# The order in which h's parts, the norms' row and the store of o are made in a pipelined graph kernel

**Profiler page.** How to read it: one execution, slowest core, us unless ns; L and a number is a source line. 1 busy time by engine, 2 the same in 40 slices (tenths; PEclk the granted TensorE clock), 3 DMA queues, 4 the chain that set the end, 5 groups by cost and what they waited for, 6 DMA issues and landing times.

```text
span 1083.8 us, 17182 instructions
## 1 busy us (share of the span) xinstructions
PE 988.0 (91%) x5788; PEld 580.2 (54%) x5788; DVE 774.5 (71%) x2326; ACT 632.9 (58%) x1243; POOL 430.1 (40%) x375
## 2 busy tenths in 40 slices
PE   8999899898979989799898989989899898999996
PEld 5658456463555636456463555636456463554663
DVE  5886986776777767676776777667676776776556
ACT  2776565745557665565746556665565755565523
POOL 0424353524425443453524435443443524435211
PEclk9999999899999989999899999989899998999999
DMA  7010514416051151704316051251603316041321
GB/s 252 1 39 7 142 20 111 94 40 165 21 132 54 65 141 41 164 3 112 93 40 165 21 153 33 69 136 40 165 2 121 84 40 166 21 127 20 88 59 40
DMA packets 121617, 89.14 MB, mean 82 GB/s; under 512 B 96685, under 2 KB 97593, under 8 KB 119737
## 3 DMA queue, kind: packets, MB, share of 16 engines
q1 hardware_dynamic: 120736, 87.84, 30.5%
q10 hardware_dynamic: 792, 0.20, 0.1%
HBM read 47.45 MB, written 16.98 MB: 59 GB/s over the span
## 4 chain that ended last, share of the span: by engine, by line
PE 54%; SPq 10%; DVE 10%; ACT 7%; issue 7%; DMA 6%; POOL 5%; DVEq 0%; ACTq 0%; POOLq 0%
PE bank L325 18%; PE bank L326 17%; PE bank L327 17%; SPq L253 8%; DMA ht_lo<-att_lo 5%; DVE h L1350 2%; POOL r_l L1777 2%; ACT o L905 2%; POOL y L1781 2%; POOL y_rstd L1772 1%; ACT a_g L851 1%; DVE att L1299 1%; ACT y L784 1%; SPq L268 1%; DMA vb<-r_line 1%
## 5 line engine op out<-in xcount | busy, mean ns | idle before, releaser
L1759 POOL TENSOR_TENSOR att_lo<-att,att_hi 128x512 f16<-128x512 f32 x128 | 149.5, 1171 | 85.9 <-ACT att_hi L755 85.3
L1435 DVE TENSOR_TENSOR z_lo<-bank,z_hi 128x512 f16<-128x512 f32 x128 | 88.0, 690 | 78.5 <-ACT z_hi L836 78.4
L325 PE MATMUL bank<-ht_hi,z_hi 128*128 128x256 f16 x512 | 139.5, 273 | 0.9 <-DVE o L1545 0.9
L326 PE MATMUL bank<-ht_lo,z_hi 128*128 128x256 f16 x512 | 139.6, 273 | 0.0
L327 PE MATMUL bank<-ht_hi,z_lo 128*128 128x256 f16 x512 | 139.6, 273 | 0.0
L325 PE MATMUL bank<-ht_hi,ul_hi 128*128 128x512 f16 x160 | 70.4, 440 | 56.9 <-DMA ht_lo<-att_lo 52.2
L784 ACT ACTIVATE y<-bank,bias_m,unscale_att 128x512 f32<-128x512 f32 x56 | 43.5, 777 | 133.0 <-PE bank L327 133.0
L1731 POOL TENSOR_TENSOR att_lo<-h,att_hi 128x512 f16<-128x512 f32 x60 | 79.8, 1360 | 70.0 <-ACT a_g L851 63.3
L325 PE MATMUL bank<-wvo_hi,ht_hi 128*128 128x512 f16 x256 | 97.5, 381 | 0.4 <-ACT ab_out L896 0.4
L326 PE MATMUL bank<-wvo_lo,ht_hi 128*128 128x512 f16 x256 | 97.5, 381 | 0.0
L327 PE MATMUL bank<-wvo_hi,ht_lo 128*128 128x512 f16 x256 | 97.5, 381 | 0.0
(11 more groups left out here) (222 smaller groups left out, 2482.4 us busy)
## 6 DMA issues: line engine op xcount, KB each, us to landing
x_in<-in_x SPq DMA_DIRECT2D x16, 1024.0 KB, 8.1
out_y<-o SPq DMA_DIRECT2D x30, 512.0 KB, 3.1
ab_row<-ab_line SPq DMA_DIRECT2D x14, 1024.0 KB, 5.2
uv_row<-q_line SPq DMA_DIRECT2D x14, 512.0 KB, 3.5
vb<-r_line SPq DMA_DIRECT2D x15, 256.0 KB, 5.9
uv_row<-in_wl SPq DMA_DIRECT2D x4, 256.0 KB, 3.7
y<-in_wg SPq DMA_DIRECT2D x1, 1024.0 KB, 9.6
o<-in_wv SPq DMA_DIRECT2D x1, 1024.0 KB, 11.7
```

Of the source, the lines that this page charges most:

```text
L325: pe.matmul(dst, ah, bh, start=(i == 0 and first), stop=False, skip_group_check=skip)
L326: pe.matmul(dst, ah, bl, start=False, stop=False, skip_group_check=skip)
L1435: dve.tensor_tensor(z_lo[:, g, :], bank[g % 4][:], z_hi[:, g, :], ALU.subtract)\
L1759: pool.tensor_tensor(att_lo[:, n[0], n[1], :], att[:, g % 3, :], att_hi[:, n[0], n[1], :], ALU.subtract).then_inc(s["att_lo_done"], 1)
```

**Timings so far.**

| | before |
|---|---|
| time, median of 3 runs (lowest to highest) | 1083.79 us (1083.41 to 1083.87) |
| profiled execution: its time, its span | 1085.49 us, 1083.8 us |
| TensorE matmul busy | 988.0 us (91%) |
| VectorE busy | 774.5 us (71%) |
| ScalarE busy | 632.9 us (58%) |
| GpSimd busy | 430.1 us (40%) |
| mean granted TensorE clock | 0.968 |
| chain that ended last, by engine | PE 54%, SyncE queue 10%, VectorE 10%, ScalarE 7%, issue 7%, DMA 6%, GpSimd 5% |

**Reference program.**

```python
# layer 0: attention over the 512 nodes, adj is the mixing matrix
q = einsum('c,bcn->bn', wq, x);  k = einsum('c,bcn->bn', wk, x)
att = softmax(leaky_relu(q[:, None, :] + k[:, :, None]), -1)
agg = einsum('bcn,bmn->bcm', x, att)
h = layernorm(x + relu(einsum('oc,bcm->bom', adj, agg) + bm))
# layer 1: two kernels over the 256 rows of h, adj is the causal mask
z_l, z_g, v = h @ W_lang.T, h @ W_grav.T, h @ W_V.T
zn = z_l / max(norm(z_l), eps)
A_l = relu(zn @ zn.T) * not_eye
A_g = exp(-d2(z_g) / (2 sigma^2)) * not_eye
K = w_l * row_stochastic(A_l * adj) + (1 - w_l) * row_stochastic(A_g * adj)
out = layernorm(h + (K @ v) @ W_O.T)
```

**Change tried.** Step by step: SyncE issues the x load and the two transposes of h ahead of the norms' row and of the store of the pair before. TensorE turns the norm columns (turn_r) behind the second addition of transposed halves instead of ahead of the last t product. ScalarE makes h's high parts between the two t copies, and copies the turned norms behind both shifted copies. GpSimd makes h's low parts ahead of the norms' power and no longer waits for the shifted copies. In step 0 the columns of a and b are turned behind the last v product through bank 7. In the last step ScalarE normalizes o in place of VectorE.

```diff
                         .then_inc(s["q_row_landed"], 16)
-                if p >= 1:
-                    store(p - 1)
+                if p >= 0 and r + 1 in range(PAIRS):
+                    load_x(r + 1)
+                if p >= 0 and l0:
+                    turn_h(q)
                 if p >= 0 and l0:
                     sp.wait_ge(s["r_line_landed"], 16 * (p + 1))
                     sp.wait_ge(s["neg_g_done"], 2 * p + 2)
                     sp.dma_start(vb[:, 1, :], r_line.rearrange("n p -> (n p)").partition_broadcast(P))\
                         .then_inc(s["r_row_landed"], 16)
-                if p >= 0 and r + 1 in range(PAIRS):
-                    load_x(r + 1)
-                if p >= 0 and l0:
-                    turn_h(q)
+                if p >= 1:
+                    store(p - 1)
...
                     elif k == 3:
                         pe.wait_ge(s["r_out_done"], p + 1)
-                        if new:
+                        if new and p > 0:
                             pe.wait_ge(s["ab_out_done"], p + 1)
...
                     pe.wait_ge(s["ab_cols_done"], p + 1)
+                    if at(p, 0):
+                        pe.wait_ge(s["ag_done"], 2)
                     pe.wait_ge(s["q_out_done"], p + 1)
-                    pe.transpose(bank[3][0:4 * NC, 0:P], ab_cols[:].rearrange("p t k -> p (t k)"), ident[:])\
+                    pe.transpose(bank[7 if at(p, 0) else 3][0:4 * NC, 0:P], ab_cols[:].rearrange("p t k -> p (t k)"), ident[:])\
                       .then_inc(s["ab_out_mm"], 1)
...
                     t_product(2)
                     t_product(3)
-                    turn_r()
                 else:
...
-                    for k in range(3):
+                    for k in range(4):
                         t_product(k)
-                    if l0:
-                        turn_r()
-                    t_product(3)
                 add_transposed(0)
                 add_transposed(1)
-                if not l0:
+                if l0:
+                    turn_r()
+                else:
                     norm_rows()
                 v_product(0)
...
+                v_product(3)
                 if at(p, 0):
                     turn_ab()
-                v_product(3)
...
-                    act.activation(ab_out[0:4 * NC, :], bank[3][0:4 * NC, 0:P], ACT.Copy)\
+                    act.activation(ab_out[0:4 * NC, :], bank[7 if at(p, 0) else 3][0:4 * NC, 0:P], ACT.Copy)\
...
                     t_copy(0)
                     if new:
                         uv_rows(0)
+                    h_hi_tile(0)
+                    h_hi_tile(1)
                     t_copy(1)
+                    h_hi_tile(2)
+                    h_hi_tile(3)
                     if new:
                         uv_rows(1)
-                    for k in range(4):
-                        h_hi_tile(k)
                     t_shifted(0)
+                    t_shifted(1)
                     r_out_rows()
-                    t_shifted(1)
                     o_norm(1)
                 else:
                     for g in range(8):
                         z_hi_tile(g)
                     t_copy(0)
                     t_copy(1)
+                    o_norm(0)
                     t_shifted(0)
                     t_shifted(1)
+                    o_norm(1)
...
                 v_hi_tile(2)
-                if at(p, 0):
-                    ab_out_rows()
                 k_scale()
...
                 v_hi_tile(3)
+                if at(p, 0):
+                    ab_out_rows()
...
-            def o_norm(pair, j):
...
-                def o_norms():
-                    if p > 0:
-                        o_norm(p - 1, 0)
-                        o_norm(p - 1, 1)
...
                     o_stats()
                     sq_tile(0)
-                    o_norms()
+                    o_shifts(p - 1)
                     neg_g_tile(0)
...
+                if l0 and p >= 0:
+                    for k in range(4):
+                        h_lo_tile(q, k)
                 if p > 0:
                     norm_power()
                 if l0 and p >= 0:
-                    pool.wait_ge(s["shift_done"], 2 * p + 2)
-                    for k in range(4):
-                        h_lo_tile(q, k)
                     wait(pool, s["kt_lo_landed"], 16 * p)
```

**After the run.** Change in run time: -3.4%.

| | before | after |
|---|---|---|
| time, median of 4 runs (lowest to highest) | 1083.60 us (1081.38 to 1083.87) | 1046.06 us (1045.31 to 1048.80) |
| profiled execution: its time, its span | 1085.49, 1083.8 us | 1045.65, 1043.9 us |
| mean granted TensorE clock | 0.968 | 0.990 |
| VectorE busy | 774.5 us (71%) | 789.8 us (76%) |
| chain that ended last: PE, SyncE queue, VectorE, ScalarE | 54, 10, 10, 7% | 33, 1, 22, 20% |

The ratio is 0.9662, 95% interval 0.9641 to 0.9684: 3.4% faster. The time lies in the range, 19 us above the 1027 us that were forecast.

What follows compares the result with a forecast made beforehand. TensorE's waits at the top of repeated steps, with half clock behind them, cost about 7.75 us a step; with 2 to 3 us of waiting left, some 4.4 us over 13 steps gain 57 us: 1027 us, range 1003 to 1056.

Steps and rivals of the forecast that it cites:

- the wait at the top of the step would go: Top of each repeated step: TensorE's 4.35 us wait for h's low part goes, parts transposed near 507, needed about 513.7.
- the norms' row would then be what TensorE waits for: Repeated step: row lands at 510 to 511, should by about 508; TensorE waits 2 to 3 us.
- the norm columns would find their power done: Transpose of the norm columns, turned some 2 us later behind two additions: its 1.2 us wait for the power should go.
- 4.4 us a step: Net gain forecast for each repeated step, after a remaining wait of 2 to 3 us.
- 7.75 us a step: TensorE's cost per repeated step before: waits of 4.35 and 1.2 us, plus some 2.2 us at half clock.
- 2 to 3 us of waiting left, part of it at half clock: Repeated step: TensorE's remaining wait, for the norms' row, part of it at the low clock.
- 13 equal steps: The forecast counted its 4.4 us gain over 13 steps, 57 us in all.
- Step 0 left at no cost: The forecast summed only the gain of 13 repeated steps and gave no cost for step 0.
- 57 us forecast: Whole kernel: some 4.4 us gained a step over 13 steps, giving 1027 us.

**Why the forecast of a gain held and its size did not.**

The main cause of the 37.5 us: h's turned parts reach the next step before TensorE asks for them. Before, TensorE waited 52.2 us in 12 waits of some 4.35 us at the top of the steps, and ran the first products behind each at half the clock (512 columns in 0.43 us); after the change no such wait is left, the repeated step falls from 64.90 to 60.91 us, and 12 of them give 47.8 us. Step 0 gives 8.4 us of it back.

- **That the wait at the top of the step would go: right.** The forecast was that h's low parts, made ahead of the norms' power, and turns issued ahead of the store would be in time. After the change the second turn is issued 13.6 us earlier in the step (488.29, against 515.00 less 13.15 us, the distance of the two steps), and TensorE's first product with it starts at 501.55 without a wait. In the old kernel the SyncE queue stood in the store from 492.98 to 506.00; h's high parts were ready at 499.90, and their turn was issued at 507.45. The Trainium skill, page "DMA: Bandwidth & Descriptors", section "Anatomy of one DMA — SWDGE (gpsimd) path", says that DMA engines do not wait on semaphores, and that such a wait is spent on the issuing sequencer, before dispatch; the trace agrees for SyncE: what stood behind the waiting store was not issued, though its data were ready.
- **That the parts of the change belong together: not in the forecast, and the runs show it.** With the queue's order alone the old kernel took 1142.6 us (5.4% slower): the turn still waited for late low parts, and the norms' row then waited behind the turn. With the queue's order alone put back, the new kernel took 1123.8 us (3.6% slower than before). With the norm columns turned early again it took 1087.5 us (0.4% slower than before), TensorE waiting 4.2 us a step for a power that now follows the low parts. The later turning by itself brought 0.3%. No part that was run alone makes the gain. GpSimd's and ScalarE's new order was not run by itself; that the early low parts are needed is read from the first of these runs, where the second turn went out at 533.02, as soon as GpSimd had made the last low part (532.99).
- **That the norms' row would then be what TensorE waits for: right, and smaller than forecast.** The row was expected at VectorE at 510 to 511 in the old step's time, where it stood at 512.36 before, and came at 510.94 (497.79 plus 13.15). The wait for the values' low parts behind it is 1.38 us a step (16.5 us in the 12 intervals), where 2 to 3 were forecast.
- **That the norm columns would find their power done: wrong by a little.** 0.8 us a step of the old 1.2 remain, since the power now starts when the low parts end, at 488.23, and ends at 489.68, 0.8 us after its reader stands ready.
- **4.4 us a step: measured 3.98, and the term that was mis-sized is the clock.** The forecast took 7.75 us a step for what the old waits cost, 2.2 of it for the half clock behind them. In the 12 intervals TensorE's waits were 5.57 us a step before and are 3.32 after, and its busy time fell by 1.73 us a step: that is all that the clock cost, in place of 2.2. The two differences, 2.25 and 1.73, make the 3.98.
- **2 to 3 us of waiting left, part of it at half clock: other waits stand there.** The 3.32 us are 1.38 for the values, 0.95 for z's low parts, 0.80 for the power and 0.20 for the a and b columns, and the clock is whole: granted at 1.00 in these intervals, against 0.96 before. Waits for z's low parts and for the columns were not foreseen. That the sum of what is left comes out near the forecast's (7.75 less 4.4, some 3.35) is luck.
- **13 equal steps: wrong, 4.4 us.** Only 12 intervals are of the long kind, and the 52.2 us were 12 waits; the 13th, the last, fell by 0.15 us, from 56.35 to 56.20. No x is loaded there, the first turn held the old queue for 3.76 us in place of some 7, and TensorE waited only 0.3 us at its first z product (969.51).
- **Step 0 left at no cost: wrong, 8.4 us, the largest term.** The sum counted repeated steps alone, though the diff changes step 0 in the queue and in the place where a and b are turned. There h is made late, so a row put behind h's turns is issued 10.7 us later (126.06 against 115.40), and TensorE, which now turns the a and b columns in a bank that it gets only when VectorE has used the row, waits 11.7 us. With the row alone put first in step 0 the kernel took 1040.5 us, and with the columns back in their place as well 1037.2 us, with step 0's stretch at 57.38 us against 57.12 before the change.

Together: of 57 us forecast, 5 are the size per step (12 x 0.42), 4.4 the 13th step and 8.4 step 0. That leaves 39 us; the profiled spans differ by 39.9 us, the medians by 37.5.

**What to carry to other kernels.**

SyncE's queue issued in order, and one waiting store held all that stood behind it for 13 us; so entries belong in such a queue in the order in which they become ready, but moving one forward also moves what it waits for ahead of all the rest, and its producers have to move first or with it (the queue's order alone cost 5.4% here). Where a reordering holds in every step of a pipeline, the first step, where producers stand in another order, has to be read by itself: one row cost 5.5 us there. And a sum over repeated steps should count the intervals of the trace, not the loop's rounds.

**What the runs showed of the hardware.**

Some things had not been expected in their size.

VectorE was slower beside GpSimd's low parts. While GpSimd made the four low parts (483.10 to 488.27), VectorE's row sums with two inputs took 1.64 and 1.72 us in place of 0.74 us, and the four h tiles, which overlap them in part, took 2.76 us in place of 1.92 us. VectorE, in the kernel after, then two lines of the kernel before:

```profile
481.81 2.76 DVE L1345 TENSOR_SCALAR h<-y,y_mv,y_rstd 128x512 f32<-128x512 f32 x4 [0.43 <-POOL y_rstd L1762]
484.49 1.64 DVE L1294 SCALAR_TENSOR_TENSOR att<-uv_row,cut 128x512 f32<-128x512 f32 x1
487.09 1.72 DVE L1294 SCALAR_TENSOR_TENSOR att<-uv_row,cut 128x512 f32<-128x512 f32 x1
488.75 0.74 DVE L1294 SCALAR_TENSOR_TENSOR att<-uv_row,cut 128x512 f32<-128x512 f32 x1
...
504.77 1.64 DVE L1299 SCALAR_TENSOR_TENSOR att<-uv_row,cut 128x512 f32<-128x512 f32 x1
507.67 0.91 DVE L1309 SCALAR_TENSOR_TENSOR ab_cols<-den_rec,cut 128x8 f32<-128x8 f32 x1
```

The first three lines cost 0.84 + 0.90 + 0.98 = 2.7 us a step, but not all of it is new: in the kernel before, the low parts ran from 504.26 to 509.67 and slowed other VectorE work (one row sum took 1.64 us, and L1309 0.91 us where it took 0.17 at 495.95 in the kernel after). Over the 12 intervals VectorE's busy time grew by 1.28 us a step (559.56 to 574.97 us), on an engine which now stands in the chain that ended last with 22%. The Trainium skill, page "SBUF — State Buffer", section "Who interferes with whom", says that a VectorE instruction with two inputs from SBUF contends with a GpSimd instruction that reads SBUF; the trace agrees for the low parts: the row sum that began after the last of them took 0.74 us again, though GpSimd's power of the norms, of 4 numbers a partition, ran beside it.

The first turn of h held the SyncE queue for 7.50 us where 1 MB of x had been issued 0.83 us ahead of it, and for 2.45 us where that load had been issued 6.07 us ahead. The store and the norms' row went out just ahead of the 7.50 us turn as well, but in the old kernel's last two steps with such a turn, which load no x, the turn behind these two alone took 3.76 and 3.78 us. The first of them:

```profile
960.70 0.41 SPq L299 DMA_DIRECT2D vb<-r_line  x1
961.15 3.76 SPq L253 DMA_TRANSPOSE ht_hi<-att_hi  x1
```

In the repeated steps after the change TensorE's clock was granted whole (1.00), with single waits of up to 1.7 us. It went to 1.2 GHz behind waits of 4.6 us (the kernel before) and 6.8 us (the queue's order put back), and behind one of 2.84 us in step 0 with the norms' row put first and the a and b columns back in their place: there 512 columns took 0.43 us.
